# Top-k attention on one Trainium2 core: which engine sums and scales the chosen probabilities, and in which order TensorE and ScalarE issue a tile's work

**Profile.** One profiled execution on the slowest core, in us unless ns is written; L12 is line 12 of the kernel. 1 busy time (PEld: TensorE's weight loads), 2 busy tenths in 40 slices (PEclk: granted clock), 3 DMA queues, 4 the chain that ended last, 5 costly groups with the idle time before them and its releaser, 6 DMA issues.

```text
span 1583.6 us, 50044 instructions
## 1 busy us (share of the span) xinstructions
PE 1414.1 (89%) x17733; PEld 1091.6 (69%) x17765; DVE 1112.7 (70%) x4634; ACT 886.0 (56%) x1860; POOL 687.6 (43%) x1335
## 2 busy tenths in 40 slices
PE   6999999998786798888779869998999999999998
PEld 5888888887665455445476546666777777788886
DVE  6777877985131799999946844444889989866664
ACT  5566665664423364555403245554588888865553
POOL 4555554676333586656226511112434334333331
PEclk9999999998655577878759979998999999999999
DMA  7040000000545500000020010000000000000000
GB/s 173 2 118 0 0 0 2 6 16 28 160 125 139 105 17 14 0 0 0 1 65 0 1 35 0 0 0 1 3 3 0 0 1 3 2 9 8 7 15 21
DMA packets 66609, 42.77 MB, mean 27 GB/s; under 512 B 24589, under 2 KB 62954, under 8 KB 66346
## 3 DMA queue, kind: packets, MB, share of 16 engines
q1 hardware_dynamic: 64426, 36.78, 9.2%
q0 software_dynamic: 2048, 4.20, 0.9%
HBM read 28.38 MB, written 12.58 MB: 26 GB/s over the span
## 4 chain that ended last, share of the span: by engine, by line
PE 39%; DVE 20%; issue 7%; ACT 5%; POOL 2%; DMA 2%; DVEq 1%; SPq 0%; POOLq 0%; ACTq 0%
DVE arena L1939 5%; DVE arena L1933 4%; PE ps L769 4%; PE ps L778 4%; PE ps L2642 3%; PE ps L2649 3%; PE ps L2723 3%; PE ps L2636 2%; PE ps L2281 2%; PE ps L2692 2%; PE ps L2703 2%; PE ps L2795 2%; PE ps L2711 2%; PE ps L2764 1%; PE ps L1383 1%
## 5 line engine op out<-in xcount | busy, mean ns | idle before, releaser
L3155 POOL TENSOR_TENSOR arena<-arena 128x512 f32<-128x512 f32 x64 | 67.8, 1059 | 112.7 <-DVE arena L3079 112.7
L2401 DVE TENSOR_SCALAR_CACHE_REDUCE thr_hits<-thr_abs,thr_candidate 128x512 bf16<-128x512 f32 (+1 forms) x248 | 101.7, 476 | 0.0
L1939 DVE MATCH_REPLACE8 arena<-arena 128x64 f32<-128x64 f32 x512 | 101.6, 208 | 0.1
L1933 DVE MAX8 arena<-arena 128x8 f32<-128x64 f32 x512 | 75.9, 210 | 6.3 <-POOL arena L1819 5.4
L2642 PE MATMUL ps<-arena,toeplitz 96*128 96x128 f32 x512 | 72.0, 285 | 9.3 <-ACT arena L2874 4.0
L2211 PE MATMUL ps<-ident,arena 128*64 128x128 f32 x256 | 44.9, 333 | 36.4 <-DVE arena L1995 36.3
L533 DVE TENSOR_REDUCE arena<-ps 128x16 f32<-128x1024 f32 x32 | 39.1, 1223 | 54.2 <-PE ps L354 54.2
L662 POOL TENSOR_TENSOR ln_veps<-ln_mv,eps 128x4 f32<-128x4 f32 x32 | 9.1, 285 | 154.2 <-DVE ln_mv L656 154.2
L611 POOL TENSOR_TENSOR arena<-arena 128x1024 f32<-128x1024 f32 x32 | 61.4, 1918 | 31.5 <-DVE arena L552 31.5
L778 PEld LDWEIGHTS ps<-arena,toeplitz 128*128 128x128 f32 x512 | 63.5, 192 | 16.0 <-issue 13.4
L2642 PEld LDWEIGHTS ps<-arena,toeplitz 96*128 96x128 f32 x512 | 63.7, 195 | 15.0 <-ACT arena L2874 12.4
(11 more groups left out here) (450 smaller groups left out, 4283.2 us busy)
## 6 DMA issues: line engine op xcount, KB each, us to landing
arena<-L_ffn_packed SPq DMA_DIRECT2D x48, 128.5 KB, 2.2
toeplitz<-ssm_toeplitz_scratch SPq DMA_DIRECT2D x2, 2048.0 KB, 18.4
f_rows<-arena SPq DMA_DIRECT2D x2, 1536.0 KB, 10.1
arena<-f_rows SPq DMA_DIRECT2D x12, 256.0 KB, 3.2
f_outs<-arena SPq DMA_DIRECT2D x12, 256.0 KB, 2.2
ssm_toeplitz_scratch<-ssm_padded_kernel SPq DMA_DIRECT2D x1, 2048.0 KB, 11.8
out<-x_res SPq DMA_DIRECT2D x8, 256.0 KB, 2.3
arena<-ctx SPq DMA_DIRECT2D x2, 768.0 KB, 5.8
```

Of the source, the lines that this page charges most:

```text
L1933: ins = V.max(m8[:, r, h, :], src[:, s, h, :])
L1939: ins = V.match_replace(W2[:, s, h, :], m8[:, r, h, :], src[:, s, h, :], TAKEN)
L2401: ins = V.tensor_scalar(self.hits[:, j, at:at + n], self.abs[:, at:at + n], self.cand[:, c:c + 1].bitcast(F32), 0.0, ALU.is_ge, ALU.add, a ...
L3155: G_.tensor_tensor(probs, probs, rc[:, s, :].unsqueeze(2).to_broadcast([P, heads, CTX]), ALU.mult).then_inc(s_prob.sem, 1)
```

**Starting point.**

| | before |
|---|---|
| median of 3 runs | 1582.64 us |
| profiled execution, own time | 1585.32 us |
| its span in the profile | 1583.6 us |
| mean granted TensorE clock | 0.897 of full |
| VectorE busy, whole span | 1112.7 us (70%) |
| ScalarE busy, whole span | 886.0 us (56%) |
| TensorE matmul busy, whole span | 1414.1 us (89%) |
| the four `max`/`match_replace` rounds: first and last `max` | 513.3 and 778.8 us |

**Reference program.**

```python
Q = (x_text @ Wq).reshape(Bb, Tt, H, DH)
K = (x_vision @ Wk).reshape(Bb, Gg, H, DH)
scores = jnp.einsum('bthd,bghd->bhtg', Q, K) / np.sqrt(DH)
scores = jnp.where(vision_mask[:, None, None, :], scores, -jnp.inf)
topv, topi = jax.lax.top_k(scores, K_TOP)
probs = jax.nn.softmax(topv, axis=-1)
attn = jnp.zeros_like(scores).at[bi, hi, ti, topi].set(probs)
attn_mean = attn.mean(axis=1)
c_t = jnp.einsum('btg,bgd->btd', attn_mean, x_vision @ Wv) * text_mask[..., None]
x = layernorm(x_text, g_norm_in, b_norm_in)
scale_in, shift_in = jnp.split(c_t @ W_film_in + b_film_in, 2, axis=-1)
x = x * (1.0 + mod_gate * scale_in) + mod_gate * shift_in
y = s4d(x, ...)                       # convolution over the sequence
scale_out, shift_out = jnp.split(c_t @ W_film_out + b_film_out, 2, axis=-1)
y = y * (1.0 + mod_gate * scale_out) + mod_gate * shift_out
```

**Patch.**

`m8`, the list of the values found, gets two slots by tile and moves to a scratch tile that an earlier stage used; each head's 32 values lie together in it. ScalarE takes the exponentials of this list with an accumulated sum (`act_sums`, at the end of its step), so VectorE's sum over 64 places goes. ScalarE also multiplies the reciprocal by the row mask and scales the four heads' probabilities (`act_scale`, in its next step); VectorE keeps the selection and the reciprocal. ScalarE handles the keys before the exponentials of the tile, with the query's copy (`act_query`) left where it was, and copies the transposed probabilities after the keys. TensorE issues the turn and the keys of tile t + 2 and the film bias product before the attention product.

```diff
@@ -1694,7 +1694,11 @@
     W = cv.f32(2, H, CTX)
     W2 = cv.f32(2, H, CTX)
     EX = cv.f32(2, H, CTX)
-    m8 = cv.f32(4, H, 8)
+    cv.at += 4 * H * 8
+    spare = k.thresholds.hits[:].rearrange("p a b -> p (a b)").bitcast(F32)
+    m8 = spare[:, 0:2 * H * 32].rearrange("p (s h r j) -> p s r h j", s=2, r=4, h=H)
+    top = spare[:, 256:256 + H * 32].rearrange("p (h j) -> p h j", h=H)
+    m8_list = spare[:, 0:2 * H * 32].rearrange("p (s h j) -> p s h j", s=2, h=H)
     nm, sums, rec = cv.f32(2, H), cv.f32(2, H), cv.f32(2, H)
     vs = cv.f32(2, 2, D)
     aT = cv.f32(2, P)
@@ -1714,7 +1718,8 @@
     xt_full, xt_laid, q_full, q_laid, k_full, k_laid = (sem(n) for n in ("xT_full", "xT_laid", "q_full", "q_laid", "k_full", "k_laid"))
     s_full, s_laid, s_masked, v_full, v_laid = (sem(n) for n in ("scores", "scores_laid", "masked", "v_full", "v_laid"))
     tk = sem("top", 16 * TILES)
-    e_done, sel_done, n_step, a_done = sem("exp"), sem("selected"), sem("norm_step", 3 * TILES), sem("attn")
+    e_done, sel_done, n_step, a_done = sem("exp"), sem("selected"), sem("recip"), sem("attn")
+    r_done, sum_done = sem("recip_masked"), sem("top_sums")
     a_full, a_laid, c_full, cT_laid, f_full, f_laid = (sem(n) for n in ("attnT_full", "attnT_laid", "cT_full", "cT_laid", "film_full", "film_laid"))
     xs_step, xs_done = sem("xs_step"), sem("xs_done")
 
@@ -1930,16 +1935,16 @@
                 e.wait_ge(tk.sem, tk.at(before_round - 1 + half))
                 e.nop(nofuse=True)
             for h in (2 * half, 2 * half + 1):
-                ins = V.max(m8[:, r, h, :], src[:, s, h, :])
+                ins = V.max(m8[:, s, r, h, :], src[:, s, h, :])
             ins.then_inc(tk.sem, 1)
         for half in range(2):
             e.wait_ge(tk.sem, tk.at(before_round + 1 + half))
             e.nop(nofuse=True)
             for h in (2 * half, 2 * half + 1):
-                ins = V.match_replace(W2[:, s, h, :], m8[:, r, h, :], src[:, s, h, :], TAKEN)
+                ins = V.match_replace(W2[:, s, h, :], m8[:, s, r, h, :], src[:, s, h, :], TAKEN)
             ins.then_inc(tk.sem, 1)
         if r == 0:
-            V.tensor_scalar(nm[:, s, :], m8[:, 0, :, 0], -SCALE, None, ALU.mult).then_inc(nm_done.sem, 1)
+            V.tensor_scalar(nm[:, s, :], m8[:, s, 0, :, 0], -SCALE, None, ALU.mult).then_inc(nm_done.sem, 1)
 
     def norm_a(e, t, s):
         e.wait_ge(ln_rstd_done.sem, ln_rstd_done.at(t + 1))
@@ -1985,14 +1990,8 @@
         e.wait_ge(tk.sem, tk.at(16 * t + 16))
 
         V.scalar_tensor_tensor(flat(EX[:, s, :, :]), flat(W2[:, s, :, :]), TAKEN, flat(EX[:, s, :, :]), ALU.is_equal, ALU.mult).then_inc(sel_done.sem, 1)
-        e.wait_ge(sel_done.sem, sel_done.at(t + 1))
-        V.tensor_reduce(sums[:, s, :], EX[:, s, :, :], AX.X, ALU.add).then_inc(n_step.sem, 1)
-        e.wait_ge(n_step.sem, n_step.at(3 * t + 1))
+        e.wait_ge(sum_done.sem, sum_done.at(t + 1))
         V.reciprocal(rec[:, s, :], sums[:, s, :]).then_inc(n_step.sem, 1)
-        e.wait_ge(n_step.sem, n_step.at(3 * t + 2))
-        V.tensor_scalar(rec[:, s, :], rec[:, s, :], tmask[:, t:t + 1] if isinstance(t, int) else tmask[:, bass.ts(t, 1)], None, ALU.mult).then_inc(n_step.sem, 1)
-        e.wait_ge(n_step.sem, n_step.at(3 * t + 3))
-        V.tensor_tensor(EX[:, s, :, :], EX[:, s, :, :], rec[:, s, :].unsqueeze(2).to_broadcast([P, H, CTX]), ALU.mult).then_inc(a_done.sem, 1)
 
     def dve(e):
         V = nc.vector
@@ -2082,6 +2081,8 @@
             last = nc.scalar.activation(kbd[:, s, :, h, :], ps[:, 2, 0:P].rearrange("p (b j) -> p b j", b=2), ACT.Copy,
                                         scale=head_of[:, h:h + 1])
         last.then_inc(k_laid.sem, 1)
+
+    def act_query(e, t, s):
         e.wait_ge(q_full.sem, q_full.at(t + 1))
         nc.scalar.copy(qT[:, s, :], ps[:, 1, 0:P]).then_inc(q_laid.sem, 1)
 
@@ -2091,6 +2092,16 @@
         e.wait_ge(b_rstd.sem, b_rstd.at(t + 1))
         e.nop(nofuse=True)
         nc.scalar.activation(XS[:, t, :], k.xn[:, s, 0, :], ACT.Copy, scale=k.rstd[:, 1, s:s + 1]).then_inc(b_out.sem, 1)
+
+    def act_scale(e, t, s):
+
+        e.wait_ge(n_step.sem, n_step.at(t + 1))
+        nc.scalar.activation(rec[:, s, :], rec[:, s, :], ACT.Copy, scale=tmask[:, t:t + 1] if isinstance(t, int) else tmask[:, bass.ts(t, 1)]).then_inc(r_done.sem, 1)
+        e.wait_ge(r_done.sem, r_done.at(t + 1))
+        e.wait_ge(sel_done.sem, sel_done.at(t + 1))
+        for h in range(H):
+            last = nc.scalar.activation(EX[:, s, h, :], EX[:, s, h, :], ACT.Copy, scale=rec[:, s, h:h + 1])
+        last.then_inc(a_done.sem, 1)
 
     def act_scores(e, t, s):
         e.wait_ge(s_full.sem, s_full.at(t + 1))
@@ -2107,11 +2118,14 @@
         e.wait_ge(v_full.sem, v_full.at(t + 1))
         nc.scalar.copy(vs[0:CTX, s, :, :].rearrange("p b d -> p (b d)"), ps[0:CTX, 4, 0:2 * D]).then_inc(v_laid.sem, 1)
         if film:
-            e.wait_ge(a_full.sem, a_full.at(t))
-            nc.scalar.copy(aT[0:CTX, o, :], ps[0:CTX, 5, 0:P]).then_inc(a_laid.sem, 1)
+            act_scale(e, t - 1, o)
         if more(t, 2):
             e.wait_ge(xt_full.sem, xt_full.at(t + 3))
             nc.scalar.copy(k.xnT[:, s, 0:P], ps[:, 0, 0:P]).then_inc(xt_laid.sem, 1)
+            act_keys(e, t + 2, s)
+        if film:
+            e.wait_ge(a_full.sem, a_full.at(t))
+            nc.scalar.copy(aT[0:CTX, o, :], ps[0:CTX, 5, 0:P]).then_inc(a_laid.sem, 1)
         e.wait_ge(nm_done.sem, nm_done.at(t + 1))
         for h in range(H):
             last = nc.scalar.activation(EX[:, s, h, :], W[:, s, h, :], ACT.Exp, bias=nm[:, s, h:h + 1], scale=SCALE)
@@ -2120,11 +2134,18 @@
             e.wait_ge(c_full.sem, c_full.at(t))
             nc.scalar.copy(cT[:, o, :], ps[:, 6, 0:P]).then_inc(cT_laid.sem, 1)
         if more(t, 2):
-            act_keys(e, t + 2, s)
+            act_query(e, t + 2, s)
         if more(t, 3):
             act_norm_u(e, t + 3, o)
         if film:
             act_film(e, t - 1, o)
+        act_sums(e, t, s)
+
+    def act_sums(e, t, s):
+        e.wait_ge(tk.sem, tk.at(16 * t + 14))
+        for h in range(H):
+            last = nc.scalar.activation(top[:, h, :], m8_list[:, s, h, :], ACT.Exp, bias=nm[:, s, h:h + 1], scale=SCALE, accum_out=sums[:, s, h:h + 1])
+        last.then_inc(sum_done.sem, 1)
 
     def act_film(e, t, s):
         e.wait_ge(xs_done.sem, xs_done.at(t))
@@ -2134,6 +2155,7 @@
         nc.scalar.copy(FO[:, t, :], ps[:, 7, 2 * D:4 * D]).then_inc(f_laid.sem, 1)
 
     def act_last_film(e, t, s):
+        act_scale(e, t, s)
         e.wait_ge(a_full.sem, a_full.at(t + 1))
         nc.scalar.copy(aT[0:CTX, s, :], ps[0:CTX, 5, 0:P]).then_inc(a_laid.sem, 1)
         e.wait_ge(c_full.sem, c_full.at(t + 1))
@@ -2151,6 +2173,7 @@
             e.wait_ge(xt_full.sem, xt_full.at(t + 1))
             nc.scalar.copy(k.xnT[:, t, 0:P], ps[:, 0, 0:P]).then_inc(xt_laid.sem, 1)
             act_keys(e, t, t)
+            act_query(e, t, t)
         act_norm_u(e, 2, 0)
         act_scores(e, 0, 0)
         pipelined_tiles(e, lambda t, s: act_step(e, t, s), tail=4)
@@ -2219,9 +2242,11 @@
             last = T.matmul(ps[:, 6, b * SEQ:(b + 1) * SEQ], vs[0:CTX, s, b, :], aT[0:CTX, s, b * SEQ:(b + 1) * SEQ], start=True, stop=True)
         last.then_inc(c_full.sem, 1)
 
-    def pe_film(e, t, s):
+    def pe_film_bias(e, t):
         e.wait_ge(f_laid.sem, f_laid.at(t))
         T.matmul(ps[:, 7, :], k.ones, bf[0:1, :], start=True, stop=False)
+
+    def pe_film(e, t, s):
         e.wait_ge(cT_laid.sem, cT_laid.at(t + 1))
         T.matmul(ps[:, 7, :], cT[:, s, :], wf, start=False, stop=True).then_inc(f_full.sem, 1)
 
@@ -2237,12 +2262,12 @@
         for b in range(2):
             last = T.matmul(ps[0:CTX, 4, b * D:(b + 1) * D], cg[:, s, b * CTX:(b + 1) * CTX], wv, start=True, stop=True)
         last.then_inc(v_full.sem, 1)
-        if film:
-            pe_attn(e, t - 1, o)
         if more(t, 2):
             pe_turn(e, t + 2, s)
             pe_keys(e, t + 2, s)
         if film:
+            pe_film_bias(e, t - 1)
+            pe_attn(e, t - 1, o)
             pe_context(e, t - 1, o)
         if more(t, 2):
             pe_query(e, t + 2, s)
@@ -2263,6 +2288,7 @@
             pe_query(e, t, t)
         pe_scores(e, 0, 0)
         pipelined_tiles(e, lambda t, s: pe_step(e, t, s), tail=4)
+        pe_film_bias(e, TILES - 1)
         pe_attn(e, TILES - 1, 1)
         pe_context(e, TILES - 1, 1)
         pe_film(e, TILES - 1, 1)
```

**After the run.** Change in run time: +1.2%.

| | before | after |
|---|---|---|
| median | 1580.73 us (10 runs) | 1600.2 us (9 runs, 1590.58 to 1604.85) |
| ratio after / before | | 1.0118, 95% interval 1.0095 to 1.0141 |
| span of the profiled execution | 1583.6 us | 1596.8 us |
| first `max` of the 32 tiles | 513.3 us | 509.5 us |
| last `max` of the 32 tiles | 778.8 us | 791.5 us |

The kernel became slower by 1.2%, 19.5 us in the medians. In the profiles the loss is 13.2 us, and all of it lies ahead of the convolution: 14.3 us later there, 1.1 us shorter behind it. The profile after entered the stage of the tiles 3.8 us earlier than the profile before; in the eight profiles of this document that point lies anywhere between 505.4 and 514.8 us. From the first `max` to the convolution's products the stage itself took 296.1 us instead of 278.2, 18.0 us more. So the stage is to be compared by its length, not by its end.

What follows compares the result with a forecast made beforehand. VectorE bounded the 32 tiles at 8.18 us; afterwards ScalarE would, with 7.1 to 7.3 us of work plus 0.6 waiting, 7.8 us a tile. Saving 32 x 0.4 = 13 us gave 1570 us, range 1548 to 1590.

Steps and rivals of the forecast that it cites:

- VectorE bounds the tile and would need only about 6.9 us: Stage of 32 tiles: VectorE, busy 128.26 of 134 us, sets 8.18 us a tile; alone afterwards about 6.9 us.
- The two figures given for it: VectorE alone after the change: a tile in about 6.9 us, and 42 us over 32 tiles.
- ScalarE becomes the bound: Stage of 32 tiles: ScalarE, 4.55 us a tile before, rises to about 7.1 to 7.3 us of work.
- four short exponentials with sums: ScalarE's added exponentials with sums in each tile: an estimated 1.2 to 1.4 us.
- ScalarE's waiting at full clock: ScalarE's sums behind the film copies, which wait for four TensorE products in turn: 0.6 us of waiting left a tile.
- most of a microsecond: VectorE's idle time before its reciprocal in each tile, claimed as most of a microsecond.
- full-clock length of 7.8 us: Tile bounded by ScalarE, its work plus 0.6 us of waiting: 7.8 us, 0.4 less than before.
- should rather rise: TensorE's clock in the stage, 0.81 before: shorter gaps in a denser pipeline should raise it.
- the forecast's own two lengths: Tile in the stage: 7.8 us at full clock, some 10 us in slow stretches through the chain ScalarE-TensorE-ScalarE.
- this side, at 1590 us: Slow TensorE stretches lengthen the serial chain: mean tile 8.4 us, time 1590 us; chance of slower 0.23.

**Why the prediction was wrong: the tile now follows TensorE's clock, and the clock fell.**

The forecast was 1570 us, 0.7% faster; the kernel measured 1600.2 us, 1.2% slower. The main cause: a tile's length no longer comes from VectorE, which took 8.2 us at either TensorE clock, but from a closed loop of ScalarE and TensorE that takes 7.5 us at full clock, mostly 9.0 to 9.6 us where the granted clock was 0.63 to 0.65, and 10.6 us at half clock throughout, where TensorE alone is busy for 10.15 us; and TensorE was granted less of its clock, 0.73 in the middle of the stage against 0.81. From the fourth tile's reciprocal to the last one the mean tile was 8.82 us (548.64 to 795.73 us, 28 tiles) against 8.13 before (553.11 to 780.75): 19.5 us more over these 28 tiles, as much as the medians differ.

- **That VectorE bounds the tile and would need only about 6.9 us: right.** Its busy time in a tile fell from 7.8 to 6.5 us (99.16 of 134 us at 8.82 us a tile), and it then waited for ScalarE's sums, 60.0 us in 30 tiles. (The two figures given for it do not quite agree: 8.18 less 1.37 us is 6.8, and 32 x 1.37 is 44 us, not 42; nothing hangs on it.)
- **That ScalarE becomes the bound: right at full clock only.** There it was busy for 6.88 of 7.50 us. Its work was estimated at 7.1 to 7.3 us a tile and measured 6.9 to 7.0. But only 7 of the 28 tiles ran at full clock throughout, and in those at half clock throughout TensorE was the busy one. The estimate for the four short exponentials with sums was 1.2 to 1.4 us, measured 1.23 (653.25 to 654.48); ScalarE's waiting at full clock was put at 0.6 us and measured 0.42; the full-clock tile was estimated at 7.8 us and measured 7.5.
- **The wait before the reciprocal, "most of a microsecond": mis-sized.** It was 2.0 us a tile (60.0 / 30).
- **That the full-clock length of 7.8 us can stand for the mean, because the clock "should rather rise" in a denser pipeline: this is the step that failed.** The clock fell from 0.81 to 0.73 of full. An estimate from the forecast's own two lengths, 7.8 us at full and 10 us at half clock: at 0.81 TensorE spends 38% of the time at half clock and the mean tile is 8.5 us, at 0.73 it is 54% and 8.85 us, and a gain over 8.18 us would have needed about 0.89. So the kernel would have been slower even at the clock of before, and the fall to 0.73 gives 32 x 0.67 = 21 us, against 19.5 measured. The prediction had named this side, at 1590 us, and given it 0.23. Half-clock stretches were in the trace before too, harmless because VectorE was slower than the loop around them.

What the runs showed of the cause. With all arithmetic back on VectorE and only the new order of issue kept, the kernel took 1587.6 us and the stage of the tiles 282.3 us, against 278.2 before and 296.1 with the work moved. So most of the loss comes from the moved work; 4.2 us of the stage's 18.0, and 7 us of the medians' 19.5, came with the order alone. With the sums issued ahead of the film copies instead of behind them, the same work took 1575.1 us: the sums then fell into ScalarE's wait for the film product, and a full-clock tile took 6.9 us; the clock rose to 0.80. With one useless product of 256 columns in TensorE's idle time before the attention product, the changed kernel took 1584.5 us and its clock was 0.83. With only the scaling on ScalarE the kernel took 1594.1 us at a clock of 0.65; with the same useless product added, 1557.3 us at 0.96. The added product computes nothing that is used and stands in front of the attention product; what changed for the better with it is the clock. How it raised the clock is not shown: in the kernel with only the scaling on ScalarE the clock fell although TensorE had not been idle for more than 0.44 us at a time in the 9 us before, and in the kernel before it stayed full through an idle time of 2.51 us. Within the changed kernel the runs agree: spans of 1588.1 and 1588.9 us go with mean clocks of 0.897 and 0.899, spans of 1602.6 and 1603.1 us with 0.884 and 0.886.

The Trainium skill, "TensorE: Matmul & The Clock Gate", section "HAM oscillation — how this bites in real kernels", describes a kernel in which TensorE's wait for data in every round of the loop throws it back to half clock each time. The pair of runs with 0.65 and 0.96 agrees in so far as more work on TensorE kept its clock up; in the run at 0.65, though, no such wait stood ahead of the fall, only idle times of up to 0.44 us.

The two causes, the place of the sums and the clock, overlap: issuing the sums earlier also raised the clock to 0.80. How the 19 us divide between them isn't settled; the added product alone took back about 15 us, the earlier sums alone 25 us. One comparison gives an estimate of the place by itself: with the sums early the kernel took 1575.1 us at a clock of 0.80, with the sums late and the added product 1584.5 us at 0.83, so the place was worth some 9 us at about the same clock, if the added product itself costs nothing. Open also is why the new order alone measured 7 us above before (1587.6 against 1580.5): in its profile the granted clock early in the stage was 0.60 against 0.75 and the stage took 4.2 us more, and 3.1 us lie behind the stage.

**What to carry to other kernels.**

When work leaves the bounding engine, write out the loop that will bound next, price it at both clocks of TensorE that the trace shows, and weight the two lengths by a clock that may be lower than today's; slack on the old bounding engine is what hid the half-clock tiles. In an in-order engine, put work that another engine waits for ahead of a copy that has to wait itself: here the same four sums, moved across two copies, were worth 25 us, part of it through a higher clock. The Trainium skill, "Perfetto Trace Analysis", section "Identifying the Most-Contended Engine", says to optimize the busiest engine first; here that engine, VectorE at 128 of 134 us, was relieved by more than a microsecond a tile and the kernel lost 19 us, so the measurement adds that what is moved must not lengthen a serial loop elsewhere.

**What the runs showed of the hardware that was not expected.**

A product whose result nobody reads made two kernels faster, by about 15 and 36 us, with the granted clock rising from 0.73 to 0.83 and from 0.65 to 0.96. The clock did not follow single idle times: it stayed full through one of 2.51 us in the kernel before, and in the kernel with only the scaling on ScalarE it fell between 632 and 633 us although TensorE had not been idle for more than 0.44 us at a time in the 9 us before. The last of these idle times, on TensorE's timeline:

```profile
632.39 0.94 PE L2243 MATMUL ps<-arena 64*128 64x64 f32 x4 [0.44 <-ACT arena L2130]
```

It could also stay at half through a long stretch of nearly unbroken work. From the windows of the kernel with only the scaling on ScalarE, without the added product (length, TensorE busy first, granted clock before the last two columns):

```profile
633.50:659.00 25.50, 24.67 (x72) 13.57 (x73) 18.72 (x147) 14.00 (x51) 11.73 (x34) 0.50 0.00 0
```

TensorE was busy for 24.67 of 25.50 us there, and its clock was 0.50 throughout. An exponential of 32 columns with an accumulated sum is two instructions on ScalarE, and four such pairs took 1.23 us, more than the 0.97 us that four plain scalings of 64 columns took from the first's start to the next instruction (655.33 to 656.30).
